# First layer on TensorE: context matmuls moved ahead of the covered samples' total, output bias ahead of the context's turning

### Which function is being tuned?

```python
K = einsum('bmd,ed->bme', ctx, Wk) + bk;  V = einsum('bmd,ed->bme', ctx, Wv) + bv
Qp = einsum('bqd,ed->bqe', layernorm(x), Wq) + bq
off = einsum('bqd,ed->bqe', Qp, Woff) + boff          # 16 heads x 5 samples
loc_x = mod(ref + off + loc, length - 1)              # position in the context
...
sk = 0.5 * (w0 * gather(Kh, i0) + w1 * gather(Kh, i1))   # same for sv
attn = softmax(einsum('bhqd,bhqkd->bhqk', Qh / sqrt(16), sk))
ctx0 = einsum('bhqk,bhqkd->bhqd', attn, sv)
x = x + tanh(g_xattn[0]) * (einsum('bqd,ed->bqe', ctx0, Wo) + bo)
```

### What does the change do?

Of the last four context tiles' products, three are issued ahead of the wait for the coverage counts and of the total, and one behind it. And the bias of the output's first half is issued ahead of the turning of its context, and no longer between the turning and the products. Nothing is added or removed.

```diff
@@ -1418,12 +1418,12 @@
             kv0_products(6, 7)
             pe.wait_ge(u_ready, 1)
             offsets(1)
-            kv0_products(7, 12)
+            kv0_products(7, NCT - 1)
             pe.wait_ge(sum_ready, 3)
             for b in range(B):
                 ins = pe.matmul(bank[0][0:1, 0:1], onesf[:, 0:1], a_cov[:, b:b + 1], start=(b == 0), stop=(b == B - 1))
             ins.then_inc(sum_mm, 1)
-            kv0_products(12, NCT)
+            kv0_products(NCT - 1, NCT)
             pe.wait_ge(q0_ready, NT // 2)
 
 
@@ -1459,8 +1459,8 @@
                 for i in range(QT // 2):
                     pe.matmul(bank[OUT0_BANKS[b] + i], onesf[0:1, :], bc(bo0[:].unsqueeze(1), [1, 2, D]), start=True, stop=False)
 
+            out0_bias(0)
             transposes(ctx0, ctxT_mm, 0, D, ctxn_ready, 0, [0])
-            out0_bias(0)
             out0_products(0)
             pe.wait_ge(prepk_lo, KCHUNKS)
             transposes(ctx0, ctxT_mm, 0, D, ctxn_ready, 0, [1])
```

### What does the profiler show before the change?

How to read it: one execution, slowest core, us unless ns; L and a number is a source line. 1 busy time by engine, 2 the same in 40 slices (tenths; PEclk the granted TensorE clock), 3 DMA queues, 4 the chain that set the end, 5 groups by cost and what they waited for, 6 DMA issues and landing times.

```text
span 1060.7 us, 17382 instructions
## 1 busy us (share of the span) xinstructions
PE 974.7 (92%) x6506; PEld 576.8 (54%) x6506; DVE 772.0 (73%) x1445; ACT 489.3 (46%) x708; POOL 290.8 (27%) x439
## 2 busy tenths in 40 slices
PE   8888985899999978999689999999999999899998
PEld 4423342544444443999344444445688778744446
DVE  4789878899999833355379999995754645699966
ACT  2464341277777740111016777776311222347763
POOL 3655621133333303001311343322500310013230
PEclk9799986999999986899899999999999999999999
DMA  6788931112340062797441124111154243110001
GB/s 203 231 267 275 362 98 45 54 32 68 123 133 26 4 177 82 250 360 276 115 149 47 48 52 128 46 25 42 61 180 156 83 138 122 28 45 13 8 1 40
DMA packets 79182, 121.82 MB, mean 115 GB/s; under 512 B 9733, under 2 KB 52904, under 8 KB 79090
## 3 DMA queue, kind: packets, MB, share of 16 engines
q1 hardware_dynamic: 59278, 79.29, 24.3%
q10 hardware_dynamic: 19044, 39.22, 10.5%
q0 software_dynamic: 768, 2.10, 0.6%
HBM read 92.10 MB, written 27.81 MB: 113 GB/s over the span
## 4 chain that ended last, share of the span: by engine, by line
PE 70%; DVE 20%; issue 3%; ACT 2%; DMA 2%; POOL 2%; ACTq 0%; SPq 0%; DVEq 0%; POOLq 0%
PE bank L1563 15%; PE bank L1597 15%; PE bank L1813 11%; DVE arena L2334 10%; PE st_bank L1743 4%; PE bank L1755 4%; PE st_bank L1582 3%; PE bank L1361 2%; PE st_bank L1813 2%; PE st_bank L1511 2%; PE bank L1651 1%; PE bank L1616 1%; PE st_bank L1349 1%; DVE arena L2045 1%; DVE bnst L1916 1%
## 5 line engine op out<-in xcount | busy, mean ns | idle before, releaser
L2334 DVE TENSOR_REDUCE arena<-bank 128x1 f32<-128x512 f32 x640 | 397.1, 681 | 33.7 <-PE bank L1563 32.8
L1208 ACT ACTIVATE arena<-st_bank 128x1024 f32<-128x1024 f32 x320 | 312.3, 1022 | 136.9 <-PE st_bank L1582 135.8
L1563 PE MATMUL bank<-g_a 64*128 64x512 f32 x480 | 182.3, 480 | 11.1 <-DVE arena L2334 2.7
L1597 PE MATMUL bank<-arena,vaug 128*9 128x256 f32 (+2 forms) x2560 | 168.5, 381 | 1.3 <-ACT arena L1208 1.3
L1563 PEld LDWEIGHTS bank<-g_a 64*128 64x128 f32 x480 | 73.9, 184 | 124.0 <-DVE arena L2334 99.4
L1813 PE MATMUL bank<-g_a,g_w 128*128 128x512 f32 x512 | 117.4, 390 | 1.1 <-POOL g_a L959 1.1
L1582 PE MATMUL st_bank<-g_a 64*128 64x512 f32 x480 | 115.2, 417 | 0.0
L1813 PEld LDWEIGHTS bank<-g_a,g_w 128*128 128x128 f32 x512 | 95.9, 188 | 21.9 <-POOL g_a L959 1.9
L926 POOL COPY arena<-arena 8x32 f32<-8x32 f32 x160 | 34.7, 217 | 257.7 <-issue 137.0
L1597 PEld LDWEIGHTS bank<-arena,vaug 128*9 128x9 f32 (+2 forms) x2560 | 55.8, 92 | 75.3 <-issue 39.9
L1563 PE MATMUL bank<-g_x,g_a 64*128 64x512 f32 x160 | 63.5, 496 | 8.9 <-DVE arena L2334 3.5
(11 more groups left out here) (329 smaller groups left out, 1441.1 us busy)
## 6 DMA issues: line engine op xcount, KB each, us to landing
arena<-in_glu_w SPq DMA_DIRECT2D x39, 512.0 KB, 3.3
arena<-kv_table SPq DMA_DIRECT2D x11, 1024.0 KB, 7.9
ctxT<-in_glu_w ACTq DMA_DIRECT2D x22, 512.0 KB, 6.5
arena<-in_w SPq DMA_DIRECT2D x20, 512.0 KB, 5.9
kparts<-arena ACTq DMA_DIRECT2D x12, 512.0 KB, 5.4
arena<-in_w ACTq DMA_DIRECT2D x12, 512.0 KB, 3.7
xnT<-kv_table SPq DMA_DIRECT2D x5, 1024.0 KB, 7.2
g_a<-kparts SPq DMA_DIRECT2D x24, 192.0 KB
```

What stands on the lines that cost most here:

```text
L1208: act.activation(prob[sl % PROBS], st_bank[sl % 2][:], ACT.Exp, scale=scale).then_inc(exp_ready, 1)
L1563: pe.matmul(bank[TURN_BANKS[place % 3]], Qc[gi % KQ_BUFS][rows, qt * P:(qt + 1) * P], Kc[gi % KQ_BUFS][rows, half * CH:(half + 1) * CH], s ...
L1597: ins = pe.matmul(bank[7][at:at + dh + 1, 0:D], vaug[l][:, b * KT + 2 * m + i, h0 + hh, :], tiles[:, a], start=(m == 0 and i == 0), stop=( ...
L2334: dve.tensor_reduce(mxh[gi % 2][:, col, hf:hf + 1], bank[TURN_BANKS[place % 3]], AX.X, ALU.max).then_inc(max_red, 1)
```

### How fast was the old version?

| | before |
|---|---|
| time, median of 3 runs | 1061.91 us (1059.49 to 1064.58) |
| profiled execution: time, span | 1062.42 us, 1060.7 us |
| PE, DVE, ACT, POOL busy | 92%, 73%, 46%, 27% |
| chain that ended last | PE 70%, DVE 20%, issue 3% |
| granted clock, 61.0 to 64.7 us / 64.7 to 68.4 us | 1.00 / 0.54 |
| granted clock, 139.6 to 143.0 / 143.0 to 148.5 / 148.5 to 155.0 us | 0.53 / 0.67 / 1.00 |

### What did the forecast say?

TensorE was taken to bound most of the program, with the path through VectorE where the change acts. The sum was 1061.9 - 1.6 (exponential wait less late total) + 0.9 (bias move) = 1061.2 us, range 1057.0 to 1065.4.

### Faster or slower?

About level: a run takes 0.48% less time than it did.

| | before | after |
|---|---|---|
| time, median of 9 runs each | 1061.91 us | 1057.24 us |
| ratio to before, 95% interval | | 0.9952 (0.9932 to 0.9973), or 4.7 us in the medians |
| profiled execution: time, span | 1062.42, 1060.7 us | 1059.87, 1058.1 us |
| PE, DVE, ACT, POOL busy | 92%, 73%, 46%, 27% | 92%, 73%, 46%, 27% |
| granted clock, 34 to 48 us (ahead of the change) | 0.51 | 0.88 |

The change makes the kernel 0.5% faster: small, but the interval leaves out both no effect and the 0.7 us that was forecast.

A forecast was written before the change was run, and what follows sets the result against it.

The forecast's parts named there:

- the 0.7 us that was forecast: Whole kernel: 1.6 us gained and 0.9 us lost, from 1061.9 to 1061.2 us, under 0.1%.
- TensorE's idle gap ahead of the total is filled: First layer, TensorE: context products 12 to 14 fill the 3.73 us idle from about 60.9 us.
- the last product ends near 74 us: TensorE, last context product behind the total: ends near 74 us instead of 78.3.
- the wait for the exponential goes: VectorE, first layer: the exponential is done before VectorE asks, so the 3.02 us wait goes.
- what is won there is carried to the end of the preparation: Key and value preparation: VectorE is busy almost without a gap until 112 us, so 1.6 us is carried through.
- its rival: Late total delays VectorE 1.4 us, saved wait returns in prepared keys' transfers near the end: 1064.2 us; no chance given.
- It charged 1.4 us: VectorE, first layer: the total comes at 70.9 us and VectorE's flag at 71.1, 1.4 us later than before.
- the size of the wait that goes: VectorE's wait for the exponential behind the last context copy: 3.02 us, all of it removed.
- the net of 3.0 - 1.4 = 1.6 us: VectorE in the first layer: saved exponential wait less the later flag, 1.6 us gained.
- The prediction's 78.4 us for the sum: VectorE's reduction behind the exponential: starts at about 80.03 + 1.4 - 3.02 = 78.4 us.
- The bias ahead of the turning: Output's first half: the copies (1.08 us) lie open, products begin near 144.7 us, not 143.03, and end 0.9 us later.
- The clock after the gap: TensorE's context products: at full clock each takes 1.99 us plus its bias row, about 3.0 us in all.

### Why the gain was larger than predicted

**The main cause of the measured outcome.** With the three context products moved ahead of the total and nothing else, the kernel took 5.9 us less (ratio 0.9944, 0.9921 to 0.9966). The mechanism is VectorE's wait for the softmax's exponential: ScalarE issues that behind its copies of the last context tiles, whose products stood behind the total, for which TensorE waited idle. Moved into that idle time, the last product ended 5 to 11 us earlier (the preparation behind it began at 78.3, 79.9 and 77.3 us in three traces with the old order of work, and at 72.1 and 68.7 us in two with the new one), and the wait of 3.02, 5.97 and 5.32 us in those three was zero in the two.

Two things show that the gain comes through VectorE's softmax sum, which waited for that exponential, and not through TensorE's earlier start of the preparation. In all eight traces the stretch from the start of that sum to the end of the preparation was 58.4 to 59.9 us, while from TensorE's own start of the preparation it was 58.6 to 65.6 us, and longest where that start had been moved ahead. And with TensorE's order as before and only the exponential put ahead of ScalarE's last two copies, the sum started 12.5 us behind the coverage count and not 15.4 to 18.1, with 2.21 us of wait left, and the kernel took 2.6 us less (0.5 to 4.8). That is about half of the 5.9 us; the rest of the wait was not removed there.

Beside the rows on ScalarE: the Trainium skill, page Perfetto Trace Analysis, section Tensor Engine Instruction (MATMUL, LD_WEIGHTS), says that ScalarE and VectorE work strictly first in, first out. The traces agree: in the four with the old order on both engines the exponential started 0.4 us behind the end of the last copy (at 79.45 us in the one before), though VectorE's half of the work was ready by about 73.3 us there.

**The prediction, step by step.** It said that TensorE's idle gap ahead of the total is filled, that the last product ends near 74 us and that the wait for the exponential goes. That was right in kind; in the two traces the product ended at 72.1 and 68.7 us, which is 8.8 and 6.1 us behind the end of the coverage count where the prediction had about 9.4. It also said that what is won there is carried to the end of the preparation, and named as its rival that the gain would return in the transfers of the prepared keys. The stretch behind the sum, the same within 1.5 us in all traces, speaks for the first and against the rival.

It charged 1.4 us for the total's coming later than VectorE asks for it. The charge is real: in the trace of the products moved alone VectorE waited 1.43 us for the total, and with a fourth product ahead of it 5.68 us (in the longest of twelve executions), and that kernel was only 1.4 us faster than before (0.9987, 0.9971 to 1.0003). But it doesn't fall due in each execution: in the trace of the full change the total was formed at 65.51 us and VectorE asked at 66.27, so the wait was none.

**The step that failed** is the size of the wait that goes. The prediction took 3.02 us from the one profiled execution. In two other executions (one of the same program up to that wait, one with 14 holds, matmuls whose result nobody reads, in TensorE's idle time) it was 5.97 and 5.32 us; in a third, with 20 holds that kept the clock up, it was 3.02 us again. The execution with 5.97 us was itself a long one (1066.58 us, median 1062.59), so these are single draws and not a mean. In the execution profiled before, two things made the wait short. VectorE itself came late to it: counted from the end of its coverage count it asked after 12.4 us (GpSimd had waited 8.37 us for a window from the table), in the execution with holds after 10.2 us. And of the products behind the total only the first was slow (3.63 us), where in the execution with 5.97 us the first two were (3.78 and 3.58 us), which put the last one's end 16.4 us behind the count and not 13.7. So the net of 3.0 - 1.4 = 1.6 us was too small: counted from the end of the coverage count to the softmax's sum, three executions with the old order took 15.4, 18.1 and 15.6 us, and the two with the new one 12.6 and 10.3 us, a mean of 4.9 us less (with the old order and the clock kept up it was 13.8 us). The prediction's 78.4 us for the sum is 13.8 us on this count.

Part of this was to be read in the trace before. The gap's start was set by TensorE at the half clock (granted clock 0.51 from 34 to 48 us, one product of the context 3.75 us where others took 1.99), and its end by VectorE's coverage count. In an execution with the clock at 1.00 there (of the kernel with 14 holds put into the gap), TensorE was at the gap at 54.7 us and not at 60.9, and the products behind the total ended at 77.3 and not at 78.3. The same clock went with VectorE's own time: in the three traces with the clock at 0.51 to 0.63 GpSimd waited 7.9 to 8.4 us for its window, and VectorE would have asked for the exponential 11.2 to 12.4 us behind the count; in the five at 0.88 and 1.00 GpSimd waited 5.5 us, and it was 10.2 to 10.8 us.

**The bias ahead of the turning** was predicted to cost 0.9 us. In the whole time it can't be told from nothing: with the bias alone moved the ratio is 1.0006 (0.9984 to 1.0027). In the traces, from the first instruction of the two to the end of the output's first products, it was 12.1 us in both with the bias first. With the turning first it was 10.0 us in three (before, products moved alone, 14 holds) and 7.2, 10.4 and 11.4 us in the other three; the 7.2 us came with a granted clock of 1.00 throughout. So the sign is borne out in the traces, and the size isn't shown. Against the trace of the products moved alone, in which the bias rows (2.47 us, here 2.49) and the products (6.56 us, here 6.72) ran alike, the full change has two terms that make 1.9 of the 2.2 us: the turning, now in the slow stretch, took 1.97 us and not 1.06, and TensorE was idle for 1.02 us ahead of the products, as the copies by ScalarE (1.09 us) are no longer covered by the bias. The prediction let the products begin 6.1 us behind the first of these instructions and end 0.9 us later than before, which leaves about 4.7 us for them; they began after 5.4 us and took 6.72 us, at a granted clock of 0.54. I had kept the slow stretch at its old end.

**The clock after the gap** was part of the last product's end in the prediction, and not its main term. In the four traces with the old order and no clock kept, slow products behind the total cost 1.6 to 1.8 us in three and 4.3 us in the one in which two were slow; in both traces with the new order they ran at full speed, so the change removed this too. With 20 holds that kept the clock at full speed in the gap (the product behind the total 1.99 us and not 3.6 to 3.8 us) and the old order of products, VectorE still waited 3.02 us. The sum then started 13.8 us behind the count, 2.6 us less than the mean of the three above, and the ratio was 0.9991 (0.9968 to 1.0014), 0.9 us faster with an interval up to 3.4 us faster. Three products ahead gave at least 3.6 us by theirs. So the clock can be a part of the gain and not all of it. The Trainium skill, page TensorE: Matmul & The Clock Gate, section What's actually happening, says that this clock has two levels set by how busy the engine has lately been. The rows agree on the two levels: 1.99 and 3.75 us for the same product of the context, at 2.4 and 1.2 GHz.

**What stays open.** The profiled executions begin up to 2 us apart and differ in the clock ahead of the change, so the split of the gain between the order of the products and the clock behind the gap isn't settled: one trace puts 2.6 of 4.9 us on the clock, the times 0.9 of 5.9 us. A version with one or two products ahead, in which the total is never late, wasn't tried.

### What carries over to other kernels?

Ahead of a wait that ends at a time set by another engine, put as much independent work as fits, but no more. Three products in the gap gave 5.9 us, and a fourth took back all but about 1.4 us of it, since the result behind the wait was itself needed. Size such a gain from both ends of the wait, when the waiter asks and when the other can deliver, and not from the one wait that one profile shows; where earlier rows of the same instructions run at half the clock or wait for a transfer, the wait can be twice as long in the next execution. And look at what queues up on the engine in between: moving one exponential ahead of two copies gave 2.6 us without any change to the engine that had seemed to be the limit.

### What did the runs show of the hardware?

The same instructions ahead of the change, behind an idle stretch of TensorE of about the same length each time, got a very different clock: the granted clock from 34 to 48 us was 0.51, 0.63, 0.63, 0.88, 0.88, 0.88, 1.00 and 1.00 in the eight profiled executions, though the idle stretch ahead was 2.95 to 3.35 us in all. In the first the offsets' matmuls took 3.70 us, in the last 2.01. Between the first and one at 1.00 TensorE's arrival at the gap moved by 6.2 us (60.9 and 54.7), and the end of the last context product by only 1.1 us, as the gap took it up.

The idle stretch at the gap was 3.73, 4.31 and 9.26 us (before, bias moved alone, exponential moved alone), and the product behind it took 3.63, 3.78 and 3.63 us: a gap more than twice as long didn't make the product behind it slower. Only behind the one of 4.31 us was the second product slow too (3.58 us, else 1.99).

The clock also fell with hardly any idle time. With four products ahead of the total TensorE stood idle for 0.96 us ahead of the first, and this one and the next took 2.69 and 3.61 us (granted clock 0.50 from 61.0 to 64.7 us). With three ahead, behind the same 0.96 us, the first took 1.96 us in both traces and the clock stayed at 1.00.
